# Token tiles loaded without waiting for weight blocks, and a new order of the first value tiles

## The diff under test

The wait of token tiles 2 to 5 for weight blocks is removed. The order of the first stage is written out as one list: three tiles are transposed ahead of the first values, group 0's values run ahead, group 1's come later. The small loads of the value biases (`vb`) and of the sinks move behind later transfers, and the second memset of `q_pad` moves to just before the first rotation.

```diff
     if st == 0:
-        out.extend([("s", 0, 0), ("n", 0, 0), ("s", 0, 1), ("t", 0, 0), ("n", 0, 1), ("v", 0, 0),
-                    ("t", 0, 1), ("v", 0, 1), ("s", 0, 2), ("n", 0, 2), ("v", 1, 0), ("v", 1, 1),
-                    ("t", 0, 2), ("s", 0, 3), ("n", 0, 3), ("s", 0, 4), ("v", 0, 2), ("v", 1, 2),
-                    ("t", 0, 3), ("n", 0, 4), ("s", 0, 5)])
-        for tt in range(3, NT):
-            out.append(("v", 0, tt))
-            out.extend([(k, 0, tt + d) for k, d in (("t", 1), ("n", 2), ("s", 3)) if tt + d < NT])
-            out.append(("v", 1, tt))
+        order = ("s0 n0 s1 t0 n1 s2 t1 n2 s3 t2 n3 v00 v01 s4 t3 n4 v02 v03 s5 t4 n5 v04 t5 v05 "
+                 "s6 n6 v10 v11 s7 v12 t6 n7 v13 v14 s8 v15 v06 t7 n8 v16 v07 t8 v17 v08 v18")
+        for w in order.split():
+            out.append(("v", int(w[1]), int(w[2])) if w[0] == "v" else (w[0], 0, int(w[1])))
@@ sync
             for tt in range(NT):
-                if 2 <= tt <= 5:
-
-                    s.wait_ge(s_w[tt - 2], 16)
                 if tt >= 4:
                     s.wait_ge(s_xn, tt - 3)
                 s.dma_start(out=u_tok[tt % 4][:],
                             in_=d_u[tt * 128:(tt + 1) * 128, :]).then_inc(s_u[tt % 4], 16)
-                if tt < 2:
-                    s.dma_start(out=vb[tt][:], in_=d_vb[tt:tt + 1, :].broadcast_to([128, 256])
-                                ).then_inc(s_vb[tt], 16)
+                if tt in (3, 5):
+                    x = (tt - 3) // 2
+                    s.dma_start(out=vb[x][:], in_=d_vb[x:x + 1, :].broadcast_to([128, 256])
+                                ).then_inc(s_vb[x], 16)
@@ gpsimd
             for i in range(4):
                 g.dma_start(out=buffers[i][:], in_=d_w[i]).then_inc(s_w[i], 16)
-            g.dma_start(out=d_snk_bf, in_=d_snk_n).then_inc(s_snk, 16)
-            g.dma_start(out=snk_t[:], in_=d_snk_t).then_inc(s_snk, 16)

             g.wait_ge(s_u[6 % 4], 32)
             for i in range(4, NSLOT):
...
                 g.dma_start(out=buffers[b][:], in_=d_w[i]).then_inc(s_w[b], 16)
+                if i == 7:
+                    g.dma_start(out=d_snk_bf, in_=d_snk_n).then_inc(s_snk, 16)
+                    g.dma_start(out=snk_t[:], in_=d_snk_t).then_inc(s_snk, 16)
@@ vector
             v.memset(q_pad[0][:], 0.0)
-            v.memset(q_pad[1][:], 0.0).then_inc(s_z, 1)
...
                         if not tables:
+                            v.memset(q_pad[1][:], 0.0).then_inc(s_z, 1)
                             v.wait_ge(s_tab, 80)
```

## The program it belongs to

```python
xn = _layernorm(x, axis=-1)                      # x: (2, 4096, 2048) float32
s = _L0_attn_ref(xn, Wqkv, bqkv, Wo, bo, sinks)  # 32 heads of 64, window 64, rope, 16 sinks a head
g = _silu(_L0_ffn_ref(xn, w_gate_up, w_down))    # 2048 -> 2 x 8192 -> 2048
x = x + s * g
...
qkv = u @ Wqkv.T + bqkv
q, k = (_rope(q), _rope(k))
...
h = jax.nn.silu(gate) * up
out = jnp.einsum('bsi,hi->bsh', h, w_down)
```

## The kernel as it stood

| what | before |
|---|---|
| time, median of 3 runs | 1942.97 us (1939.36 to 1944.91) |
| profiled execution | 1943.71 us |
| span of the slowest core | 1942.2 us (cores 1932.5 to 1942.2) |
| TensorE busy | 1905.2 us (98%) |
| VectorE busy | 521.1 us (27%) |
| ScalarE busy | 387.9 us (20%) |
| chain that ended last, TensorE's share | 96% |
| SyncE waiting for weight blocks in the first 110 us | 17.7 us (blocks 0, 1) and 9.7 us (blocks 2, 3) |

### One profiled run, no edit

The page is one execution under the profiler, slowest core; times in us unless marked ns, Lnnn a source line. Parts: engine busy times, 40 slices in busy tenths (PEclk is TensorE's granted clock), DMA queues, the critical chain, the costliest instruction groups (busy, mean ns, idle before and its releaser), DMA issues.

```text
span 1942.2 us, 28954 instructions; the slowest of 8 cores (1932.5 to 1942.2 us)
## 1 busy us (share of the span) xinstructions
PE 1905.2 (98%) x10768; PEld 988.5 (51%) x10768; DVE 521.1 (27%) x1530; ACT 387.9 (20%) x999; POOL 137.1 (7%) x263
## 2 busy tenths in 40 slices
PE   4999999999999999999999999999999999999999
PEld 3655556667565665444444444444444444444444
DVE  5445454645555554300001010101010010100101
ACT  2313344434434344400000000000000000000000
POOL 1000000000000000000000000000000000000000
PEclk8999999999999999999999999999999999999999
DMA  8753546463553745354444444444755565555651
GB/s 207 179 99 62 101 68 113 83 121 71 96 102 67 129 83 94 70 98 76 76 76 76 76 76 76 76 76 76 161 110 110 97 121 98 107 112 95 124 99 37
DMA packets 101991, 188.24 MB, mean 97 GB/s; under 512 B 44624, under 2 KB 54224, under 8 KB 100704
## 3 DMA queue, kind: packets, MB, share of 16 engines
q0 software_dynamic: 37184, 134.40, 42.0%
q1 hardware_dynamic: 62368, 47.81, 8.7%
q10 hardware_dynamic: 2304, 4.20, 0.6%
HBM read 294.53 MB, written 12.65 MB: 158 GB/s over the span
## 4 chain that ended last, share of the span: by engine, by line
PE 96%; DMA 2%; ACT 0%; DVE 0%; issue 0%; DVEq 0%; POOL 0%; ACTq 0%; SPq 0%; POOLq 0%
PE bank L471 58%; PE bank L574 23%; PE bank L584 6%; PE bank L464 6%; DMA w<-w_slots 1%; PE ps_t L500 1%; DMA u_tok<-u_ext 1%; PE ps_s L491 1%; PE ps_s L488 1%; PE ps_o L515 0%; PE ps_o L516 0%; PE ps_o L518 0%; PE ps_o L517 0%; PE ps_tr L533 0%; ACT xn_tok L748 0%
## 5 line engine op out<-in xcount | busy, mean ns | idle before, releaser
L471 PE MATMUL bank<-xn,w 128*128 128x512 bf16 (+1 forms) x5376 | 1138.2, 372 | 0.0
L471 PEld LDWEIGHTS bank<-xn,w 128*128 128x128 bf16 x5376 | 521.8, 98 | 572.7 <-issue 2.4
L574 PE MATMUL bank<-h_hi,w 128*128 128x512 bf16 x1312 | 288.4, 379 | 0.0
L436 POOL DMA_DIRECT2D w<-w_slots x252 | 133.1, 530 | 1759.2 <-PE bank L471 1103.0
L574 PEld LDWEIGHTS bank<-h_hi,w 128*128 128x128 bf16 x1312 | 128.4, 98 | 154.8
L670 DVE TENSOR_TENSOR h_hi<-tg,bank 128x512 bf16<-128x512 f32 x82 | 56.4, 688 | 511.5 <-PE bank L471 511.5
L574 PE MATMUL bank<-h_lo,w 128*128 128x512 bf16 x736 | 164.1, 379 | 0.0
L731 DVE SCALAR_TENSOR_TENSOR ob<-bank,bo_sb,tg 128x512 f32<-128x512 f32 x32 | 24.0, 751 | 504.0 <-PE bank L584 504.0
L777 ACT ACTIVATE tg<-bank 128x512 f32<-128x512 f32 x82 | 49.0, 597 | 506.4 <-PE bank L471 506.3
L848 ACT ACTIVATE tg<-bank 128x512 f32<-128x512 f32 x32 | 19.1, 597 | 533.4 <-PE bank L574 533.4
L464 PE MATMUL bank<-w,xn 128*128 128x256 bf16 x1008 | 118.3, 276 | 4.0 <-DMA w<-w_slots 4.0
(11 more groups left out here) (63 smaller groups left out, 970.1 us busy)
## 6 DMA issues: line engine op xcount, KB each, us to landing
w<-w_slots POOLq DMA_DIRECT2D x254, 512.0 KB, 5.6
u_tok<-u_ext SPq DMA_DIRECT2D x9, 1024.0 KB, 12.3
ut<-u_t SPq DMA_DIRECT2D x32, 256.0 KB, 5.4
out_t<-ob SPq DMA_DIRECT2D x32, 256.0 KB, 2.8
k_c<-xr SPq DMA_DIRECT2D x192, 24.0 KB, 2.1
q_pad<-xr SPq DMA_DIRECT2D x128, 32.0 KB, 2.8
o_scr<-o_buf ACTq DMA_DIRECT2D x16, 256.0 KB, 6.0
o_sb<-o_scr SPq DMA_DIRECT2D x4, 1024.0 KB, 15.1
```

The costliest lines, as they stand in the source:

```text
L436: g.dma_start(out=buffers[b][:], in_=d_w[i]).then_inc(s_w[b], 16)
L471: ins = t.matmul(p[:, 0:ln], w[:, kc * 128:(kc + 1) * 128], xn[:, kc, lo:lo + ln], start=(kc == 0), stop=(kc == 15))
L574: ins = t.matmul(pg[hf][:], w[:, ic * 128:(ic + 1) * 128], hid(s * 16 + ic)[:, hf * 512:(hf + 1) * 512], start=(s == 0 and ic == 0), stop= ...
```

## On the chip

The kernel needs nearly the same time, 0.18% more.

The changed kernel takes 1945.4 us (median of 22 runs) beside 1942.08 us for the kernel before on the same chip: ratio 1.0018, 95% interval 1.0011 to 1.0025. It is slower by about 3.5 us (0.0018 x 1942).

The account below looks back on a forecast made before the run. Only the opening before the first gate matmuls at 81.09 us was taken to bound any gain, VectorE setting the pace behind the first value tile. The stage ending near 75, about 6 us earlier, gave 1937 us, range 1931 to 1943.5.

Parts of the forecast that it names:

- the walk through the new order: Opening: value tiles from 28 us, waits of about 1 us at tiles 4 to 6, stage ending near 75, about 6 us earlier.
- The opening: Stretch before the first gate matmuls at 81.09 us; microseconds taken off it should pass to the end one for one.
- The 4.04 us wait for a weight block: TensorE's wait before the second group's first value tiles; should go, as group 1's blocks are now used late.
- The first values: First value tile, now behind the transposes of tile 2; expected near 28 us instead of 20.
- The moved memset: One 3.47 us memset, moved from the load time to before the first rotation, where four PSUM banks should hide it.
- The way that the prediction named for a time that is not faster: Weight blocks 0 and 1 land near 33 us, values start late at low clock: 1944 us; within 0.3% 0.39, slower 0.09.

## Afterwards

### Why the prediction was wrong

The prediction was 1937 us, some 6 us off the kernel before; the measured time is 1945.4 us, about 3.5 us more.

**The main cause.** VectorE takes its work in the order of the list. There the copy of tile 3's transposes, which TensorE needs for tile 3's values, stands behind the statistics of tile 4, and tile 4 lands only at 37.4 us. (ScalarE's half of the copy stands behind tile 4 in the same way.) The transposes were done at 33.3 us and the copy ran at 41.36, so TensorE stood idle for 7.13 us, and for 3.61 us more at the next tile, whose copy stood behind tile 5's statistics. With tile 3's transposes and their copy put before tile 4's statistics in the list, and nothing else, the kernel took 1941.17 us and the loss against the kernel before was gone (ratio 0.9997). The late landing is the other half: with weight blocks 2 and 3 held until tile 4 was in, it landed at 32.07 us and the kernel took 1940.35 us. With both it took 1938.19 us, a ratio of 0.998 with an interval of 0.997 to 0.999. So these two costs are 7.4 us (0.0038 x 1942), give or take some 2 us by the intervals, of the 8.4 us between 1937 and 1945.4. With both removed TensorE ran its last transposes at 68.35 us and the first gate matmul at 74.48, where the prediction had 68 and 75: its walk through the order came out once these two costs were gone, though its single waits did not (3.15, 0.85, 0.50 and 1.59 us), so that the ends agree as closely as this is partly luck.

**The step that failed: the walk through the new order.** The prediction followed the list from the first values on and gave "waits of about 1 us at tiles 4 to 6", and none at tile 3. Measured were 7.13 us at tile 3, then 3.61, 0.50 and 1.59 us at tiles 4 to 6, and the gate matmuls began at 82.64 us instead of 75. Two things in it were wrong. The first was the order of one engine: a unit that waits for a load holds all units behind it, those that are ready too. The trace shows 5.10 us of VectorE idle with a finished set of transposes waiting. By the Trainium skill, page "TensorE: Matmul & The Clock Gate", section "Architectural detail: the array is 16× 32×32, not 1× 128×128", the queues of ScalarE and VectorE are strict FIFO. The trace agrees.

The kernel before had shown the pattern. VectorE's timeline there:

```profile
66.26 2.47 DVE L601 BATCH_NORM_STATS2 stats<-u_tok 128x6 f32<-128x512 f32 x4 [1.51 <-DMA u_tok<-u_ext]
...
70.73 0.68 DVE L616 COPY xn<-ps_tr 128x1024 bf16<-128x1024 bf16 x1
```

Tile 7's transposes were done at 67.7 us, but their copy stood behind tile 8's statistics, which had waited for their load, and TensorE waited 2.11 us before the values of tile 7. The prediction named this wait and put it down to the last token tile, copied late; the order behind it was not carried over to the new list.

**The second: when tile 4 lands.** The prediction saw that the DMA engines were full, and concluded that tiles 2 and 3 come sooner and weight blocks later. It did not carry the same sum on to tile 4. Issued at 14.75 us instead of near 27, the tile took 22.64 us instead of 12.3, for much the same bytes had to come first: by its landing the tokens' queue had moved 5.9 MB and the weights' queue 2.1, in the kernel before 6.3 and 2.3. From 25 to 38 us, while tile 4 came in, the weights' queue took 53% of the engines' time and the tokens' queue 48%; until 32 us they moved packets almost one for one (155 and 160). By the Trainium skill, page "DMA: Bandwidth & Descriptors", section "Queues, rings and completion order", each DMA engine goes round the queues that have work, packet by packet. The packet counts agree. Weight blocks 2 and 3, which nothing needed before 57 us, thus took about half of the engines from the tile that everything needed. With these blocks held back the tokens' queue had 98% from 25 to 32 us, and the tile landed 5.3 us sooner. The change also delayed the tile by itself: the bias load, moved to a place between tiles 3 and 4, filled the tokens' queue with packets of about 1 KB from 23 to 29 us, while the weights' queue moved larger ones. What that share of the delay is worth was not tried; the bias stood there in every run of the new loads.

**What was lost with the filler.** In the old order TensorE had value tiles of group 1 to do early, and had done five value tiles by 42 us; in the new order group 1 begins at 57 us, and by 42 us three were done. This part is read from the two traces and was not tried by itself. Waiting also costs beyond the wait: behind the 7.13 us the next value tile took 3.57 us, where others took 1.91, and the granted clock of 40 to 60 us was 0.74. TensorE was there at its lower level of 1.2 GHz for part of the stretch.

**What was right.** The opening alone moved, and passes on one for one: from the first gate matmul to the end it is 1859 to 1862 us on every core of both kernels. Tiles 2 and 3 did land sooner (near 18.6 and 25.6 us, before near 30.3 and 36). The 4.04 us wait for a weight block is gone. The first values began at 26.82 us, where the prediction said 28. The moved memset ran at 98.26 us on VectorE, and TensorE did not wait for it. The way that the prediction named for a time that is not faster, weight blocks 0 and 1 landing near 33 us, was not it: the values began at 26.82 us with no wait for them.

**What the halves did.** The new loads with the old order took 1947.05 us: TensorE waited 8.0 us for weight blocks, 7.5 of them for blocks 0 and 1, and the bias load that had been moved back held VectorE for some 4 us more. The new order with the old gates took 1949.85 us: tile 2 came late and the first values began at 35.53 us. So neither half carried a gain that the other spoilt, and together they still lacked the place of one copy and of two loads.

**What stays open.** About 1 us of the 8.4 is not accounted for. In the profiled execution of the kernel before, the even cores began their gate matmuls at 73.2 to 73.9 us and the odd ones at 76.4 to 81.1; in other executions it is the even core of a pair that ends later (core 2 at 1942.1 us and core 3 at 1931.3 in one). The runs show that the slowest core sets the time, and that in the changed kernel the pairs differ from their loads on (tile 4's statistics began at 33.6 to 34.4 us on the even cores and at 37.2 to 38.0 on the odd ones), but not why. With both edits all cores began the gate matmuls within 73.3 to 76.0 us. The wait of 3.15 us for tile 4's transposes that is left with both edits was not taken further; a bias load put behind tile 4 would be the next thing to try.

### What to carry to other kernels

Where several engines walk one list in order, look at each engine's own sequence: where a unit waits for a load, put it behind the units that are already fed. Moving one unit by one place was worth 4.1 us here. When the DMA engines are full, issuing a transfer earlier moves it only past what it really overtakes, so write down what has to land before each deadline, and hold back what is needed last. Before taking work of a second stream out of a stretch, see whether it was what kept the engine busy there.

### What was not expected of the hardware

A token tile issued 12 us earlier landed only some 2 us earlier (22.64 us in flight against 12.3). A bias load of 128 KB, put behind four token tiles in its queue, took 27 us to land in both orders (27.3 and 27.7). With the old order it held VectorE for some 4 us beyond the end of the first value tile, with the new one the wait was 1.4 us.
